# First attention of a six-part residual block: token groups outermost, spread steps, recurrence and routing beside it

**Profiler page.** How to read it: one execution, slowest core, us unless ns; L and a number is a source line. 1 busy time by engine, 2 the same in 40 slices (tenths; PEclk the granted TensorE clock), 3 DMA queues, 4 the chain that set the end, 5 groups by cost and what they waited for, 6 DMA issues and landing times.

```text
span 2040.0 us, 26405 instructions
## 1 busy us (share of the span) xinstructions
PE 1814.6 (89%) x9330; PEld 1443.1 (71%) x9330; DVE 1320.1 (65%) x2716; ACT 941.4 (46%) x2548; POOL 618.2 (30%) x536
## 2 busy tenths in 40 slices
PE   6999999999857878789999997999987999999866
PEld 4888888887745656566667775777765788788644
DVE  6554545456878587776544443676565778877878
ACT  3444444444333333333333222665533666666756
POOL 2002002000006455456666674454223112221100
PEclk9999999999888889899999998999999999999989
DMA  4001001000003000001000001000011001100001
GB/s 143 1 1 47 1 1 47 1 11 6 0 26 147 0 6 5 0 31 63 1 1 0 1 1 67 1 1 1 6 37 39 26 29 37 39 1 1 1 1 42
DMA packets 12883, 44.55 MB, mean 22 GB/s; under 512 B 1744, under 2 KB 2512, under 8 KB 11856
## 3 DMA queue, kind: packets, MB, share of 16 engines
q1 hardware_dynamic: 12752, 42.87, 5.9%
HBM read 40.77 MB, written 2.10 MB: 21 GB/s over the span
## 4 chain that ended last, share of the span: by engine, by line
PE 37%; DVE 15%; ACT 6%; issue 5%; POOL 2%; DMA 0%; DVEq 0%; ACTq 0%; POOLq 0%
PE bank L450 6%; PE bank L452 6%; PE bank L451 6%; PE bank L876 4%; PE bank L714 2%; PE bank L733 2%; PE bank L867 2%; PE bank L850 2%; DVE cross_attention_heads L1501 1%; ACT cross_attention_heads L1945 1%; DVE experts L1302 1%; DVE experts L1305 1%; PE bank L722 1%; ACT L1939 1%; DVE normalised_tiles L1008 1%
## 5 line engine op out<-in xcount | busy, mean ns | idle before, releaser
L1810 ACT CAST experts_split<-experts 128x512 fp32r<-128x512 f32 x112 | 69.6, 621 | 298.9 <-DVE experts L1305 298.9
L1302 DVE TENSOR_TENSOR experts<-experts,bank 128x512 f32<-128x512 f32 x112 | 76.7, 685 | 176.1 <-ACT experts L1806 143.3
L450 PE MATMUL bank<-x_channel_major,experts_split 128*128 128x512 f32 x448 | 184.6, 412 | 6.5 <-POOL experts_split L2092 6.0
L2099 POOL TENSOR_TENSOR experts_split<-experts,experts_split 128x512 fp32r<-128x512 f32 x112 | 148.9, 1329 | 136.7 <-ACT experts_split L1810 136.7
L451 PE MATMUL bank<-x_channel_major,experts_split 128*128 128x512 f32 x448 | 181.9, 406 | 0.0
L452 PE MATMUL bank<-x_channel_major,experts_split 128*128 128x512 f32 x448 | 181.5, 405 | 0.0
L2193 POOL TENSOR_TENSOR cross_attention_heads<-cross_attention_heads 128x512 f32<-128x512 f32 x64 | 70.4, 1100 | 285.4 <-DVE cross_attention_heads L1481 285.4
L584 PE MATMUL bank<-self_attention 128*128 128x256 f32 x512 | 128.4, 396 | 21.7 <-DVE self_attention L1234 21.7
L1945 ACT ACTIVATE cross_attention_heads<-cross_attention_heads,small 128x128 f32<-128x128 f32 x256 | 99.6, 390 | 90.4 <-DVE small L1505 90.4
L876 PE MATMUL bank<-cross_attention,cross_attention_heads 128*128 128x256 f32 x512 | 124.8, 387 | 15.0 <-DVE residual L1519 10.2
L584 PEld LDWEIGHTS bank<-self_attention 128*128 128x128 f32 x512 | 100.0, 197 | 40.7 <-issue 24.8
(11 more groups left out here) (303 smaller groups left out, 5002.5 us busy)
## 6 DMA issues: line engine op xcount, KB each, us to landing
qkv_weights_raw<-in_wqkv SPq DMA_DIRECT2D x12, 512.0 KB, 5.2
experts<-in_moe SPq DMA_DIRECT2D x3, 1536.0 KB, 15.0
bitnet_weights<-in_bitgu SPq DMA_DIRECT2D x8, 416.0 KB, 3.5
experts_far<-in_moe SPq DMA_DIRECT2D x2, 1536.0 KB, 10.9
residual<-in_x SPq DMA_DIRECT2D x4, 512.0 KB, 9.7
self_attention<-in_wo SPq DMA_DIRECT2D x4, 512.0 KB, 6.6
wkv<-in_ctxT SPq DMA_DIRECT2D x8, 256.0 KB, 2.8
context<-in_ctxT SPq DMA_DIRECT2D x4, 512.0 KB, 6.7
```

Of the source, the lines that this page charges most:

```text
L450: T.matmul(out_ap, w_hi, x_hi, start=first, stop=False)
L1302: V.tensor_tensor(e_hid[u], e_gate[u], bank[4 + 2 * u][:, :], ALU.mult).then_inc(e_gated, 1)
L2099: G.tensor_tensor(e_split[v][1], e_hid[n % 2], e_split[v][0].bitcast(F32), ALU.subtract).then_inc(e_h_lo, 1)
```

**Old kernel.**

- median of 3 runs: 2049.36 us (2044.37 to 2050.62)
- the profiled execution's own time: 2041.77 us
- its span, first to last instruction: 2040.0 us
- mean granted TensorE clock: 0.962
- PE busy: 1814.6 us (89%)
- DVE busy: 1320.1 us (65%)
- ACT busy: 941.4 us (46%)
- POOL busy: 618.2 us (30%)
- first attention: first projection at 15.6 us, last residual addition before 612 us
- expert units: between 612 and 1275 us

**Computes.**

```python
def _L0_attn_ref(x, W_Q, W_K, W_V, W_O, b_Q, b_K, b_V, b_O):
    q = jnp.einsum('bpd,hde->bphe', x, W_Q) + b_Q
    k = jnp.einsum('bpd,hde->bphe', x, W_K) + b_K
    v = jnp.einsum('bpd,hde->bphe', x, W_V) + b_V
    scores = jnp.einsum('bqhe,bkhe->bhqk', q, k) / ATTN_SCALE
    scores = jnp.where(causal, scores, IGNORE)
    attn = jax.nn.softmax(scores, axis=-1)
    z = jnp.einsum('bkhe,bhqk->bqhe', v, attn)
    out = jnp.einsum('bqhe,hed->bqd', z, W_O) + b_O

def step(carry, kt_vt):                      # _wkv, scanned over time
    ww = u + kt
    q = jnp.maximum(pp, ww)
    y_t = (exp(pp - q) * aa + exp(ww - q) * vt) / (exp(pp - q) * bb + exp(ww - q))
    ww2 = pp + w
    q2 = jnp.maximum(ww2, kt)
    e1b, e2b = exp(ww2 - q2), exp(kt - q2)
    carry = (e1b * aa + e2b * vt, e1b * bb + e2b, q2)

x = x + _L0_attn_ref(_layernorm(x), ...)
x = x + _L0_xattn_ref(16, 128, 256, time_decay, time_first, _layernorm(x), ctx_2048)
x = x + _L0_ffn_ref(_layernorm(x), ...)      # softmax router, top 4 of 16, experts and a shared one
x = x + _L1_attn_ref(_layernorm(x), ...)
x = x + _L1_xattn_ref(_layernorm(x), ctx_2048, mask, ...)
x = x + _L1_ffn_ref(_layernorm(x), ...)
```

**Modification.** Token groups go outermost: all four head groups of a token group follow each other, so a token group has its attention complete after every 16 steps. One set of split weights replaces two, and each third of it (queries, keys, values) is loaded and split anew for each of the 16 pairs, on GpSimd, through two raw buffers. The recurrence's buffers no longer overlap the attention's. Recurrence and routing of groups 0, 1 and 2 are added as side work at steps 19, 35 and 51; group 3's stays beside the expert units, and must be finished by unit 26 instead of 46. Their slots are spread by longer pauses. Transposes and values come two steps behind the scores, outputs three, with three buffers of probabilities (masked and exponentiated in place) and six of values. The bias of the values is fetched before the output weights. GpSimd's two products of a recurrence chunk are now made for three groups instead of two.

```diff
...
 LAST = (NHG - 1) * NG * GB
+THIRD = KT * HG * DH
+NV = 6
 UW, DW = 2 * KT * P, D
 NU, LAG = 3, 2
 ND = 3 + LAG
-WKV_UNITS = 46
+WKV_UNITS = 26
 BIT_PIECES = [(i, i * BI, BI) for i in range(4)] + [(4 + i, 4 * BI + i * BJ * D // 2, BJ * D // 2) for i in range(2)]
 
...
-        even = columns(far, "qkv_weights_split_even", 2 * WS, F32R, "right")
-        raw_a = columns(far, "qkv_weights_raw", WS, F32, "right").take(WS)
-        raw_m = raw_a.rearrange("p (m k c) -> p m k c", m=3, k=KT)
-        wqkv = [[carve.take(WS).rearrange("p (m k c) -> p m k c", m=3, k=KT) for part in range(2)] for carve in (even, odd)]
+        scope = ExitStack()
+        wr = columns(scope, "qkv_weights_split", 3 * 2 * THIRD, F32R)
+        wqkv = [[wr.take(THIRD).rearrange("p (k c) -> p k c", k=KT) for part in range(2)] for m in range(3)]
+        ar = columns(scope, "self_attention", SBUF_COLUMNS - FAR_COLUMNS - wr.width)
+        raw_a = [ar.take(THIRD) for _ in range(2)]
         wo_a = [ar.take(HG * D).rearrange("p (h d) -> p h d", h=HG) for _ in range(2)]
         qT_a = [ar.take(HG * GT).rearrange("p (h t) -> p h t", h=HG) for _ in range(2)]
         kT_a = [ar.take(HG * GT).rearrange("p (h t) -> p h t", h=HG) for _ in range(2)]
-        v_a = [ar.take(GB * HG * DH).rearrange("p (b c) -> p b c", b=GB) for _ in range(2)]
-        Sm_a, Pm_a, PT_a, ZT_a = ([four(ar.take(512)) for _ in range(2)] for _ in range(4))
+        v_a = [ar.take(HG * DH) for _ in range(NV)]
+        P_a = [four(ar.take(512)) for _ in range(3)]
+        PT_a = four(ar.take(512))
+        ZT_a = [four(ar.take(512)) for _ in range(2)]
         bv_a = [ar.take(HG * DH) for _ in range(2)]
-        bo_a = ar.take(D)
         causal = ar.take(P)
         sm.at = small_base
-        negmax_a, sums_a, rinv_a = ([sm.take(HG) for _ in range(2)] for _ in range(3))
+        negmax_a, sums_a, rinv_a = ([sm.take(HG) for _ in range(3)] for _ in range(3))
         bqs = sm.take(H)
-        far.close()
-
-
+        right = ExitStack()
...
             def first_norm(g):
-                yield from pause(2)
+                yield from pause(5)
                 for kt in range(KT):
                     turn_xt(NORM["first", g], kt)
-                    yield
-                yield from pause(2)
...
-                yield from pause(3)
+                yield from pause(5)
                 for kt in range(KT):
                     yield from wkv_chunk(KT * g + kt)
 
             def routing(g):
-                yield from pause(3)
+                yield from pause(5)
...
-                    yield
+                    yield from pause(3)
                 ts = slice(g * GT, (g + 1) * GT)
...
-                f, (hi, lo), m = 12 * p + i, wqkv[hg % 2], i // HG
-                if hg == 0:
+                g, f, m = p // NHG, 12 * p + i, i // HG
+                hi, lo = wqkv[m]
+                if p == 0:
                     pe.wait_ge(w_first, m + 1)
                 else:
-                    pe.wait_ge(w_split, 3 * (hg - 1) + m + 1)
+                    pe.wait_ge(w_split, 3 * (p - 1) + m + 1)
                 pe.wait_ge(side_read, SIDE["xt", NORM["first", g], KT - 1] + 1)
                 p2, i2 = divmod(f - 2, 12)
                 if f >= 2 and i2 < 8:
...
                 pe.wait_ge(a_PT, n)
                 pe.wait_ge(a_probs, n + 1)
                 for h in range(HG):
-                    m = T.transpose(bank[4][:, h * P:(h + 1) * P], Pm_a[n % 2][:, h, :], ident[:, :])
+                    m = T.transpose(bank[4][:, h * P:(h + 1) * P], P_a[n % 3][:, h, :], ident[:, :])
                 m.then_inc(a_turned, 1)
 
...
             def output(n):
-                hg = n // (GB * NG)
+                p = n // GB
                 pe.wait_ge(a_added, n)
                 pe.wait_ge(a_Z, n + 1)
-                pe.wait_ge(got_wo_a[hg % 2], 16 * (hg // 2 + 1))
+                pe.wait_ge(got_wo_a[p % 2], 16 * (p // 2 + 1))
                 for h in range(HG):
-                    m = T.matmul(bank[7][:, 0:D], ZT_a[n % 2][:, h, :], wo_a[hg % 2][:, h, :], start=h == 0, stop=h == HG - 1)
+                    m = T.matmul(bank[7][:, 0:D], ZT_a[n % 2][:, h, :], wo_a[p % 2][:, h, :], start=h == 0, stop=h == HG - 1)
                 m.then_inc(a_output, 1)
 
             side.add(first_norm(0))
-            side.step(5)
-            side.add(*(first_norm(g) for g in range(1, NG)))
+            side.step(14)
             for i in range(12):
                 fill(0, i)
-                side.step()
-            for n in range(NSTEP + 1):
+            for n in range(NSTEP + 3):
                 p, b = divmod(n, GB)
-                more = p + 1 < NHG * NG and n < NSTEP
-                if n == LAST + 5:
-                    side.add(wkv_group(0), routing(0))
-                elif n == LAST + 9:
-                    side.add(wkv_group(1))
+                more = p + 1 < NHG * NG
+                if n == 0:
+                    side.add(*(first_norm(g) for g in range(1, NG)))
+                if n % 16 == 3 and 16 < n < NSTEP:
+                    side.add(wkv_group(n // 16 - 1), routing(n // 16 - 1))
                 if n < NSTEP:
                     scores(n)
                 side.step()
-                if n >= 1:
-                    transposes(n - 1)
+                if 2 <= n < NSTEP + 2:
+                    transposes(n - 2)
                 side.step()
                 if more:
                     fill(p + 1, 3 * b)
-                if n >= 1:
-                    values(n - 1)
-                side.step()
+                side.step()
+                if n >= 3:
+                    output(n - 3)
                 if more:
                     fill(p + 1, 3 * b + 1)
                 side.step()
-                if n >= 1:
-                    output(n - 1)
-                side.step()
+                if 2 <= n < NSTEP + 2:
+                    values(n - 2)
                 if more:
                     fill(p + 1, 3 * b + 2)
                 side.step()
...
+            side.add(wkv_group(NG - 1), routing(NG - 1))
             sums = 0
             for i in range(NUNIT + LAG):
                 if i == WKV_UNITS:
                     side.finish()
-                    side.add(routing(3))
                 if i < NUNIT:
                     while UNITS[i][0] not in done:
                         side.step()
...
                 yield
 
             def second_norm(g, stage="second"):
...
-                yield
-                yield
+                yield from pause(5 if apart else 2)
                 for kt in range(KT):
                     split_xt(NORM[stage, g], kt)
-                    yield
+                    yield from pause(3 if apart else 1)
 
             def wkv_open():
-                dve.wait_ge(fill_done, 12 * 12)
-                dve.wait_ge(w_split, 9)
                 dve.wait_ge(wkv_w_set, 1)
                 V.tensor_scalar(wkv_w, wkv_w, -1.0, None, ALU.mult).then_inc(dve.own, dve.tick())
...
                 V.tensor_tensor(w_e1, peak[:, :, was], w_q, ALU.subtract)
                 yield
                 V.scalar_tensor_tensor(out=w_e2, in0=k, scalar=u, in1=w_q, op0=ALU.add, op1=ALU.subtract).then_inc(wkv_args, 1)
-                yield from pause(1 if g < 2 else 2)
+                yield from pause(1 if g < 3 else 2)
...
-                    dve.wait_ge(a_values, GB * (p - 1))
-                    dve.wait_ge(got_bv_a[hg % 2], 16 * (hg // 2 + 1))
-                    V.tensor_tensor(v_a[p % 2][:, b, :], bank[(12 * p + i) % 2][:, :], bv_a[hg % 2], ALU.add).then_inc(v_out, 1)
+                    dve.wait_ge(a_values, n - NV + 1)
+                    dve.wait_ge(got_bv_a[p % 2], 16 * (p // 2 + 1))
+                    V.tensor_tensor(v_a[n % NV], bank[(12 * p + i) % 2][:, :], bv_a[p % 2], ALU.add).then_inc(v_out, 1)
 
             def scores(n):
                 dve.wait_ge(a_scores, n + 1)
-                dve.wait_ge(a_exp, n - 1)
+                dve.wait_ge(a_turned, n - 2)
                 dve.wait_ge(got_causal, 16)
-                V.tensor_tensor(Sm_a[n % 2], four(bank[2 + n % 2][:, :]), causal.unsqueeze(1).broadcast_to([P, HG, P]),
+                V.tensor_tensor(P_a[n % 3], four(bank[2 + n % 2][:, :]), causal.unsqueeze(1).broadcast_to([P, HG, P]),
                                 ALU.add).then_inc(a_masked, 1)
                 dve.wait_ge(a_masked, n + 1)
-                V.tensor_reduce(negmax_a[n % 2], Sm_a[n % 2], AX.X, ALU.max, negate=True).then_inc(a_max, 1)
+                V.tensor_reduce(negmax_a[n % 3], P_a[n % 3], AX.X, ALU.max, negate=True).then_inc(a_max, 1)
 
             def norm(n):
-                u = n % 2
+                u = n % 3
                 dve.wait_ge(a_exp, n + 1)
                 V.reciprocal(rinv_a[u], sums_a[u]).then_inc(dve.own, dve.tick())
                 dve.settle()
-                V.tensor_tensor(Pm_a[u], Pm_a[u], rinv_a[u].unsqueeze(2).broadcast_to([P, HG, P]), ALU.mult).then_inc(a_probs, 1)
```

(197 more changed lines are left out.)

97 lines of the change are left out of this document (45 added, 52 removed).

**After the run.** About level: a run takes 0.48% less time than it did.

The kernel after takes 2040.13 us (median of 8 runs, 2031.36 to 2043.98), the kernel before 2049.12 us beside it: a ratio of 0.9952, 95% interval 0.9933 to 0.9971. It is faster by 9 us (0.5%) where 38 were forecast, and the time lies in the range given. The profiled execution took 2035.05 us, its span is 2033.0 us.

A forecast was written before the change was run, and what follows sets the result against it. TensorE was taken to bound the first attention while it runs without side work, but not beside a recurrence. The terms -33 - 31 + 22 + 4 gave -38 us, so 2011 us, 8 in 10 between 1983 and 2046 us.

The forecast's parts named there:

- The steps beside moved work: Attention steps with side work: VectorE 6.8 us in an 8.1 us step, in-order waits 0.4 to 0.6 us in about 44 steps, 22 us lost.
- The last steps: Second term: the attention's last 15 steps would take 122 us at the earlier 8.1 us pace instead of 153; 31 us back.
- The start: Before the first eviction: ScalarE and VectorE split all three weight parts, the third loaded late; some 4 us lost.
- The expert stage: First term: one side-work group stays, within 26 units; half of the 66 us cost of 47 disturbed units, 33 us, comes back.
- The other side: Rival: TensorE waits 4 us for reloaded weights at each of 15 changes, 60 us lost, kernel about 2071 us; slower given 0.14.

**Why the prediction was right in its direction and wrong in its size.**

The prediction was 2011 us, 38 us less, with a range of 1983 to 2046 us; 2040 us were measured, 9 us less. The direction was right, and the size was not: the attention became 58 us longer where 5 us less were expected, and the expert stage gave back 73 us instead of 33. The two errors went opposite ways, so that the time still fell into the range, by luck.

**Main cause of the measured outcome.** Moving three of four recurrence and routing groups beside the attention gave the expert stage 73 us back and the attention's last 12 steps 28 us. It cost 88 us in the steps before. Over the whole attention about 50 us of the cost were not the moved work but the price of the new loop order: with token groups outermost every third of the projection weights is split anew for each of 16 pairs on GpSimd, 162 us of GpSimd instead of about 32, and these instructions hold up VectorE's instructions from SBUF to SBUF, above all the normalisation of the probabilities and the layer normalisation. With the splits cut to 8 of 512 columns the attention ended at 615.3 us instead of 664.9, and the kernel took 1989 us, 3% less than before the change.

**The steps beside moved work, priced at 0.4 to 0.6 us each, 22 us in all: the step that failed.** The 33 steps from the 19th residual addition to the 52nd cost 76.5 us more, and beside a recurrence a step took 11.3 us instead of 8.14. The estimate took VectorE's load as the sum of its instructions, 6.8 us in a step, and put nothing for what GpSimd's splits do to them. Measured were 7.5 us of VectorE (247.0 us in 33 steps), and TensorE, which needs VectorE's results in order, stood up to 4.9 us at a time for them. The trace of the kernel before had the sign: the normalisation of the probabilities took 773 ns on average against 0.69 us undisturbed, with only a few splits beside it. Summed over VectorE's instructions up to the end of the attention, the time above each line's shortest was about 26 us before, 64 us after, and 14 us with the splits cut thin.

Of the 76.5 us in these 33 steps, 33 us went when the splits were cut thin, 22 us when VectorE's recurrence instructions were cut to 8 columns instead, and 59 us with both cuts. So the load that the prediction named cost 22 us in these steps, and 31 us with the 12 last ones, where 22 us were priced in; the larger part was the contention that it left out. The last 17 us, 0.5 us a step, were not taken apart. Over the whole attention the single cuts gave 50 us and 23 us (32 without the zeroing of buffers that the second one needs), and both together 74 us.

**The last steps, 31 us back: near in size, because two departures cancelled.** The forecast was that the last 15 steps run at the undisturbed 8.1 us. Steps 52 to 63 took 97.5 us instead of 125.8, 28 us less, which is 8.1 us each on average, but no single one took 8.1 us. The first six, with group 2's recurrence and routing beside them, took 67 us, 18 more than at that pace; this belongs to the price of moved work above. The last six, which have no projections, took 30 us, 19 less. Over the last 15 steps 22 us came back.

**The start, 4 us lost: wrong in place.** The first addition came 0.9 us sooner, not later. Over the next 18 steps 11 us were lost, and with the splits cut thin the 19th addition came at 211.4 us, where it came at 211.6 us before the change: that loss was GpSimd's splits again.

**The expert stage, 33 us back: undersized by 40 us.** From the last addition to the last unit the time fell by 73.4 us. The pace of an undisturbed unit was taken as 5.1 us, from a stretch that still had the routing of group 3 and normalisations beside it; runs of units with nothing beside them take 4.43 us (four in 17.7 us), in both kernels. At that pace 111 units need 492 us, so 125 of the 617 us between the first and last unit were excess before, and 52 of 544 us after. And more than half of the side work left the stage: before, it held the end of group 1's recurrence, those of groups 2 and 3 and the routings 1, 2 and 3, the last of them beyond unit 46; after, only the recurrence and routing of group 3. 56 us came back in the first 46 intervals between units, and 17 us in the later ones, where nothing was forecast.

**Behind the experts, no change expected: 8 us more, and open.** The program there is the same, TensorE and VectorE carry the same number of instructions, and VectorE's busy time is 575.6 us both times; TensorE's busy time rose from 711.2 to 719.9 us at a granted clock of 0.95 instead of 0.96. Against 804.8 us before, the part behind the last unit took 809 to 814 us in the changed kernel and in five built on it. But the 804.8 us come from one execution, whose mean granted clock was 0.962 and whose time was 2042 us, where 14 others of the kernel before had 0.953 to 0.958 and 2044 to 2054 us. So it is not shown that the change costs anything there.

**The other side, TensorE waiting for reloaded weights, 60 us: the price came, by another way.** No wait of TensorE for a split shows in the attention; the loads took 4.7 us and were hidden. The cost of splitting 16 times was paid by VectorE. With memsets in the splits' place, GpSimd busy with them for 173 us but reading nothing in them, the attention ended 26.9 us sooner and the two-input normalisation was back at 698 ns, which shows that this half of the cost is what GpSimd does with SBUF, not when the weights are ready. The Trainium skill, page "SBUF — State Buffer", section "Who interferes with whom", states this rule, two SBUF inputs against GpSimd's reads; the trace agrees, with a 0.69 us instruction that took 2.23 us and ended 0.55 us after GpSimd's subtraction. The other half, 23 us, stayed with the memsets, and so did the stretch of the layer normalisations (827 ns against 411 ns with the splits cut thin); that the one is the cause of the other is likely and not shown by a run.

Taking up VectorE's side results two slots later on TensorE gave 14.5 us of the attention, and the kernel took 2020 us (ratio to before 0.9853). Part of the cost was slots that lay too early for a VectorE that had become slower. The waits for those results, 25 us, went, but TensorE then stood 23.6 us for the attention's own results, which VectorE made behind recurrence instructions.

**What to carry to other kernels.**

Price GpSimd work by what it does to VectorE, not by GpSimd's own load: here 162 us on a GpSimd that was idle two thirds of the time cost 50 us. Of these, 33 us fell on the 33 steps in which VectorE was 71% busy, and nine steps with VectorE at half load lost nothing. When a loop order multiplies a preparation step, look which engine's SBUF accesses it collides with before counting its own time as hidden. Take an undisturbed pace only from a stretch that has nothing else beside it, or both the cost and the gain of moving work are misjudged. When a stage comes out at the forecast number, look at its single steps: here twelve steps averaged the forecast 8.1 us, and none of them took 8.1 us.

**What the runs showed of the hardware.**

A VectorE instruction with two SBUF inputs (128x512, 0.69 us) took up to 2.59 us when it started beside GpSimd's subtraction and 0.70 us on average beside GpSimd's memsets. Where it started before GpSimd's cast it kept its 0.69 us, and the cast took 1.3 to 1.5 us instead of 1.04. A one-input layer normalisation (128x256, 0.35 us) took 1.3 us beside the splits (four in 5.35 us) and 1.06 us beside the memsets (four in 4.23 us). Instructions with an operand in PSUM (128x512) kept their 0.69 us beside both, and so did the row maximum, which has one input, in SBUF.
